# A maximum in three bf16 parts, a router with turned operands, and a subtraction moved from GpSimd to VectorE

### What is the reference?

```python
log_D = log_fg_mat + ig[:, None, :]
max_log_D = jnp.max(log_D, axis=-1, keepdims=True)
D_mat = jnp.exp(log_D - max_log_D)
...
scores = jax.nn.softmax(x @ router_w.T, axis=-1)
topk_w, topk_idx = jax.lax.top_k(scores, K)
...
s = jax.nn.silu(x @ shared_gate) * (x @ shared_up) @ shared_down
return (y + s).reshape(orig_shape)
```

### Which lines change?

The maximum is kept in three bf16 parts (at partitions 0, 32 and 64) instead of two fp32r parts, and the selector is bf16: VectorE makes the second part in two steps and then the third. The router's weights become the stationary operand, padded to 128 columns, and the tokens move, 256 at a time; ScalarE copies the 32 rows of logits out, and two fp32 matmuls against `pair_ident` add the two halves and turn them back to one token per partition. The rest of each shared activation is subtracted by VectorE instead of GpSimd, at set places in its list.

```diff
@@ -105,14 +105,15 @@
         before_b = sb("before_b", [P, P], BF16)
         ones_b = sb("ones_b", [P, P], BF16)
         mask_b = sb("mask_b", [P, P], BF16)
-        head_sel = sb("head_sel", [P, NH, P], F32R)
+        head_sel = sb("head_sel", [P, NH, P], BF16)
         expert_no = sb("expert_no", [P, E])
         expert_row = sb("expert_row", [P, E])
         part_no = sb("part_no", [P, 1])
         minus_half = sb("minus_half", [P, ST])
 
         gate_wT = sb("gate_wT", [P, 2 * DC, FG + NH])
-        router_wT = sb("router_wT", [P, DC, 2 * E], F32R)
+        router_wT = sb("router_wT", [P, DC, P], F32R)
+        pair_ident = sb("pair_ident", [2 * E, E])
         gate_bias = sb("gate_bias", [P, 1])
         ln_row = sb("ln_row", [P, D])
         g_col = sb("g_col", [P, 2])
@@ -148,7 +149,8 @@
         key_max = sb("key_max", [FG + NH, S])
         key_log = sb("key_log", [P, 2, ST, NH])
         max_row = sb("max_row", [NH, S])
-        max_parts = sb("max_parts", [FG + NH, 2, S], F32R)
+        max_rest = sb("max_rest", [FG + NH, S])[FG:, :]
+        max_parts = sb("max_parts", [P, 2, S], BF16)
         max_log = sb("max_log", [P, ST, NH])
         norm_floor = sb("norm_floor", [P, 2, ST, NH])
         scores = area[1][:, 2 * ST * NH * VW:].rearrange("p (a n) -> p a n", a=4)
@@ -169,6 +171,7 @@
         rows = x2n[0:E].rearrange("p a j d -> p (a j) d")
         gate_rows, router_rows = rows[:, 0:3, :].rearrange("p a d -> p (a d)"), rows[:, 3, :]
         x2nT = sb("x2nT", [P, 2, DC, S], F32R)
+        logit_row = sb("logit_row", [2 * E, S])
         logits = sb("logits", [P, ST, E])
         top8 = sb("top8", [P, ST, 8])
         top8_at = sb("top8_at", [P, ST, 8], U32)
@@ -448,14 +453,14 @@
                 const(g.memset(before_b[:], 1.0))
                 const(g.memset(ones_b[:], 1.0))
                 const(g.memset(mask_b[:], 0.0))
-                const(g.memset(head_sel[:].bitcast(F32), 0.0))
+                const(g.memset(head_sel[:], 0.0))
                 const(g.memset(v_aug[:], 1.0))
                 const(g.memset(taken[:], 0.0))
-                const(g.memset(max_parts[:].bitcast(F32), 0.0))
+                const(g.memset(max_parts[:], 0.0))
                 select(identb[:], 1.0, ALU.not_equal, 0, 1, [[-1, P]])
                 select(before_b[:], 0.0, ALU.is_gt, 0, -1, [[1, P]])
                 select(mask_b[:], MASK, ALU.is_ge, 0, -1, [[1, P]])
-                for part in range(2):
+                for part in range(3):
                     select(head_sel[:], 1.0, ALU.not_equal, -FG * part, 1, [[-1, NH], [0, P]])
                 const(g.iota(expert_no[:], pattern=[[1, E]], base=0, channel_multiplier=0,
                              allow_small_or_imprecise_dtypes=True))
@@ -507,12 +512,6 @@
             def x2_stats(b):
                 rstd(b, x2_var_made, x2_var, x2_rstd, x2_rstd_made)
 
-            def keep(b, m):
-                pool.wait_ge(sh_hi_made.sem, sh_hi_made.upto(b.n, m + 1))
-                apart(pool)
-                g.tensor_tensor(sh_actT[:, 1, m, :], sh_act[:, m % 2, :], sh_actT[:, 0, m, :], ALU.subtract
-                                ).then_inc(sh_lo_made.sem, 1)
-
             def split_shared():
                 pool.wait_ge(weights_in.sem, weights_in.upto(N_SHARED - 1))
                 g.tensor_tensor(sh_flat[:, 0, :], sh_in, one[:, :].to_broadcast([P, 2 * EW]), ALU.mult
@@ -537,35 +536,23 @@
 
             def step(t, ahead=True, front=True, attend=True, route=True, rest=True):
                 N, F, A, G, H = t + 2, t + 1, t, t + -1, t + -2
-                if rest:
-                    keep(H, 1)
                 if route:
                     h_stats(G)
-                if rest:
-                    keep(H, 2)
                 if route:
                     x2_stats(G)
-                if rest:
-                    keep(H, 3)
                 if rest and route:
                     scatter(H)
                 if front:
                     values(F)
                 if ahead:
                     stats(N)
-                if route:
-                    keep(G, 0)
 
             def drain(G, H):
 
-                keep(H, 1)
                 h_stats(G)
                 x2_stats(G)
-                keep(H, 2)
-                keep(H, 3)
                 scatter(H)
                 scatter(G)
-                keep(G, 0)
 
             stats(Item(0, 0))
             other_constants()
@@ -717,6 +704,10 @@
                 s.activation(decay[:, k, S:TRI], MB[k][:, S:TRI], ACT.Exp,
                              bias=key_log[:, b.par, 1, h:h + 1], scale=-1.0).then_inc(decay_made.sem, 1)
 
+            def router(b):
+                act.wait_ge(router_made.sem, router_made.upto(b.n))
+                s.copy(logit_row[:, :], SM[0:2 * E, 0:S]).then_inc(logit_row_made.sem, 1)
+
             def top(b):
                 act.wait_ge(gap_made.sem, gap_made.upto(b.n))
                 s.activation(gap_exp[:, :], gap[:, :], ACT.Exp).then_inc(gap_exp_made.sem, 1)
@@ -784,6 +775,7 @@
                 if front:
                     max_hi(F)
                 if route:
+                    router(G)
                     shared(G, 0)
                     keep(G, 0)
                     shared(G, 1)
@@ -880,7 +873,7 @@
                 last = tr(SM[:, (3 * DC + c) * 16:(3 * DC + c + 1) * 16],
                           router_rows[:, c * P:(c + 1) * P], ident[0:E, 0:E])
             last.then_inc(wT_made.sem, 1)
-            pe.wait_ge(wT_copied.sem, 6)
+            pe.wait_ge(wT_copied.sem, 7)
 
             def turn_tile(src):
                 for c in range(DC):
@@ -950,7 +943,7 @@
                 pe.wait_ge(row_step.sem, row_step.upto(b.n))
                 pe.wait_ge(decay_made.sem, decay_made.upto(b.n, h - 1))
                 for at, n in ((0, S), (S, P)):
-                    mm(MB[k][:, at:at + n], head_sel[0:FG + NH, h, :], max_parts[:, b.par, S - n:S],
+                    mm(MB[k][:, at:at + n], head_sel[0:3 * FG, h, :], max_parts[0:3 * FG, b.par, S - n:S],
                        start=True, stop=False)
                     last = mm(MB[k][:, at:at + P], identb[:, :], mask_b[:, :], start=False, stop=True)
                 last.then_inc(max_spread.sem, 1)
@@ -986,12 +979,20 @@
                 pe.wait_ge(place_step.sem, place_step.upto(b.n - 1, 1))
                 if front:
                     pe.wait_ge(gates_read.sem, gates_read.upto(b.n + 2))
+                for c in range(DC):
+                    for part in range(2):
+                        last = mm(SM[:, 0:S], router_wT[:, c, :], x2nT[:, part, c, :],
+                                  start=(c + part == 0), stop=(c == DC - 1 and part == 1))
+                last.then_inc(router_made.sem, 1)
+
+            def logits_pe(b):
+                pe.wait_ge(wT_copied.sem, 9)
+                pe.wait_ge(logit_row_made.sem, logit_row_made.upto(b.n))
+                apart(pe)
                 for j in range(ST):
-                    for c in range(DC):
-                        for part in range(2):
-                            last = mm(SM[:, j * 2 * E:(j + 1) * 2 * E], x2nT[:, part, c, j * P:(j + 1) * P],
-                                      router_wT[:, c, :], start=(c + part == 0), stop=(c == DC - 1 and part == 1))
-                last.then_inc(router_made.sem, 1)
+                    last = mm(SM[:, j * E:(j + 1) * E], logit_row[:, j * P:(j + 1) * P], pair_ident[:, :],
+                              start=True, stop=True)
+                last.then_inc(logits_turned.sem, 1)
 
             def shared(b, m):
                 pe.wait_ge(shared_in.sem, shared_in.upto(0))
@@ -1082,6 +1083,7 @@
                     pv(A, 6)
                     pv(A, 7)
                 if route:
+                    logits_pe(G)
                     shared(G, 1)
                 if front:
                     columns(F, route)
@@ -1198,8 +1201,10 @@
             for k in range(2):
                 v.tensor_copy(gate_wT[:, :, k * FG:k * FG + NH], pe_w[:, 0:2 * DC, k * NH:(k + 1) * NH]
                               ).then_inc(wT_copied.sem, 1)
+            v.memset(router_wT[:, :, :].bitcast(F32), 0.0).then_inc(wT_copied.sem, 1)
+            dve.wait_ge(wT_copied.sem, 3)
             v.tensor_copy(router_wT[:, :, 0:E], pe_w[:, 3 * DC:4 * DC, :]).then_inc(wT_copied.sem, 1)
-            dve.wait_ge(wT_copied.sem, 3)
+            dve.wait_ge(wT_copied.sem, 4)
             v.tensor_tensor(router_wT[:, :, E:2 * E], pe_w[:, 3 * DC:4 * DC, :], router_wT[:, :, 0:E], ALU.subtract
                             ).then_inc(wT_copied.sem, 1)
 
@@ -1210,8 +1215,10 @@
             dve.wait_ge(act_const.sem, 1)
             v.tensor_scalar(ln_row[:, :], ln_row[:, :], tanh_g[:, 0:1], None, ALU.mult
                             ).then_inc(wT_copied.sem, 1)
-            dve.wait_ge(wT_copied.sem, 7)
+            dve.wait_ge(wT_copied.sem, 8)
             dve.wait_ge(pool_const.sem, FIRST_CONSTS)
```

(34 more changed lines are left out.)

### What does the profiler show before the change?

One profiled execution on the slowest core, in us unless ns is written; L12 is line 12 of the kernel. 1 busy time (PEld: TensorE's weight loads), 2 busy tenths in 40 slices (PEclk: granted clock), 3 DMA queues, 4 the chain that ended last, 5 costly groups with the idle time before them and its releaser, 6 DMA issues.

```text
span 1297.7 us, 23994 instructions
## 1 busy us (share of the span) xinstructions
PE 1111.2 (86%) x6643; PEld 912.9 (70%) x6644; DVE 749.3 (58%) x1940; ACT 387.6 (30%) x852; POOL 478.2 (37%) x368
## 2 busy tenths in 40 slices
PE   3099999999999999999999876999999999999000
PEld 2066888888888888888888764788888888887000
DVE  2835667676677677676667634544444444444365
ACT  1132344443343344343343101233232322322000
POOL 3700021222213220322122335366656657700675
PEclk9565899999999999999999978999999999999555
DMA  6010010111001110111000244555564645331798
GB/s 206 17 48 33 1 64 4 66 65 65 32 32 65 65 59 6 65 48 49 12 23 34 82 168 143 192 173 183 162 194 162 203 153 178 129 113 65 217 301 265
DMA packets 57849, 134.37 MB, mean 104 GB/s; under 512 B 7088, under 2 KB 7088, under 8 KB 57808
## 3 DMA queue, kind: packets, MB, share of 16 engines
q0 software_dynamic: 17472, 59.78, 14.1%
q1 hardware_dynamic: 26128, 48.51, 11.4%
q10 hardware_dynamic: 14208, 25.57, 5.5%
HBM read 83.23 MB, written 50.59 MB: 103 GB/s over the span
## 4 chain that ended last, share of the span: by engine, by line
PE 84%; DVE 6%; DMA 6%; issue 2%; ACT 1%; POOL 1%; DVEq 0%; POOLq 0%; ACTq 0%
PE bank L1141 18%; PE bank L1006 15%; PE bank L1159 9%; PE bank L1017 7%; PE bank L953 6%; PE bank L921 5%; PE bank L944 4%; DMA area<-routed_y,y_at 4%; PE bank L887 4%; PE bank L955 3%; PE bank L1129 3%; PE bank L992 2%; PE bank L966 2%; PE bank L968 2%; PE bank L965 2%
## 5 line engine op out<-in xcount | busy, mean ns | idle before, releaser
L1141 PE MATMUL bank<-w_ring,x2nT 128*128 x960 | 243.7, 403 | 7.1 <-DVE x2nT L1624 7.0
L1006 PE MATMUL bank<-x2nT,w_ring 128*128 128x256 f32 x1536 | 206.3, 293 | 3.2 <-DVE sh_act L1426 3.2
L1141 PEld LDWEIGHTS bank<-w_ring,x2nT 128*128 128x128 f32 x960 | 175.7, 190 | 46.8 <-issue 11.8
L1006 PEld LDWEIGHTS bank<-x2nT,w_ring 128*128 128x128 f32 x1536 | 195.6, 199 | 3.8 <-issue 3.6
L492 POOL DMA_INDIRECT routed_x<-x2n,slot_u x64 | 63.2, 988 | 250.8 <-DVE slot_u L1418 236.2
L1159 PE MATMUL bank<-w_ring,sh_actT 128*128 x480 | 125.4, 396 | 2.3 <-DVE sh_actT L1619 2.3
L513 POOL TENSOR_TENSOR sh_actT<-sh_act,sh_actT 128x256 fp32r<-128x256 f32 x64 | 46.8, 732 | 203.8 <-ACT sh_actT L732 203.8
L609 POOL TENSOR_TENSOR w_ring<-area,one 128x3072 fp32r<-128x3072 f32 x14 | 74.2, 5303 | 114.5 <-PE bank L1159 114.5
L1606 DVE SCALAR_TENSOR_TENSOR ctxT<-ctxT,bank 128x256 f32<-128x256 f32 x80 | 33.7, 421 | 142.5 <-ACT ctxT L834 142.5
L1159 PEld LDWEIGHTS bank<-w_ring,sh_actT 128*128 128x128 f32 x480 | 90.0, 188 | 24.3 <-issue 3.0
L1017 PE MATMUL bank<-w_ring,sh_actT 128*128 128x512 f32 x384 | 102.4, 418 | 2.3 <-DVE sh_act L1426 1.4
(11 more groups left out here) (192 smaller groups left out, 2007.7 us busy)
## 6 DMA issues: line engine op xcount, KB each, us to landing
x2n<-routed_x SPq DMA_DIRECT2D x80, 256.0 KB, 2.7
routed_y<-cs_in ACTq DMA_DIRECT2D x80, 256.0 KB, 2.1
base_out<-in_x_dram SPq DMA_DIRECT2D x16, 512.0 KB, 4.8
cs_in<-in_ctx_dram SPq DMA_DIRECT2D x16, 512.0 KB, 3.5
area<-n_L_ffn_expert_gate_dram POOLq DMA_DIRECT2D x16, 512.0 KB, 4.1
area<-in_L_ffn_expert_up_dram POOLq DMA_DIRECT2D x16, 512.0 KB, 5.8
area<-n_L_ffn_expert_down_dram POOLq DMA_DIRECT2D x16, 512.0 KB, 7.1
out_dram<-area SPq DMA_DIRECT2D x32, 256.0 KB, 4.3
```

The source lines that it names most:

```text
L1006: last = mm(GU[m][:, at:at + S], w[:, w_part, c, m * P:(m + 1) * P], x2nT[:, x_part, c, :], start=(c + p == 0), stop=(c == DC - 1 and p == 2))
L1141: last = mm(bank[2 + t.par][:, :], xtT[:, x_part, t.par, c * P:(c + 1) * P], w_gu[:, bass.ds(slot, 1), w_part, c, :].rearrange("p a i -> p ...
```

### How long did it take before?

| what | value |
|---|---|
| median of 3 runs | 1300.96 us (1299.69 to 1302.8) |
| the profiled execution | 1299.23 us, span 1297.7 us |
| granted TensorE clock, mean | 0.913 |
| PE busy | 1111.2 us, 86% |
| DVE busy | 749.3 us, 58% |
| ACT busy | 387.6 us, 30% |
| POOL busy | 478.2 us, 37% |

### What did the forecast say?

The prediction took TensorE to bound the kernel. From 1301 us it took 65 for the spread maximum and 10 for the router and added 6 for new waits: 1232 us, range 1215 to 1254.

### What happened to the run time?

Change in run time: -5.4%.

The changed kernel takes 1230.51 us (median of 4 runs, 1228.84 to 1234.02) beside 1301.88 us for the kernel before (4 runs): a ratio of 0.9455, interval 0.9427 to 0.9482. The profiled execution took 1231.0 us, with a span of 1229.5 us beside 1297.7.

The account below looks back on a forecast made before the run.

Parts of the forecast that it names:

- TensorE sets the pace: Attention stage: TensorE bounds the kernel, busy for all 200.00 us of a 200 us stretch; one batch takes 41.54 us.
- A head's spread falls from 0.84 to 0.33 us: Spread maximum on TensorE: all-bf16 matmuls save 0.51 us a head, 65 us over 8 heads in 16 batches.
- gaps where fp32r and bf16 matmuls alternate: Spread maximum on TensorE: a head's 0.84 us includes gaps between alternating types, which all-bf16 should run without.
- The router saves 0.6 us a batch: Router on TensorE: 1.8 us becomes about 1.0 plus 0.2 for turning the logits back; 10 us saved in all.
- VectorE stays off the path, new waits cost 6 us: VectorE gains 2.5 us a batch, 85% busy, off the path; 0.4 us a batch allowed for new waits, 6 us.
- the slower way: VectorE keeps its idle 12.7 us a batch and adds 2.5: 1341 us; slower by over 0.2% had chance 0.02.
- 16 equal batches: Whole kernel: the head saving was counted over 16 batches, 65 us in all.
- the 0.41 us of the prediction: VectorE's added subtractions, four for shared activations and two for the maximum: 0.41 us each, 2.5 us a batch.

### Why was the prediction right in its time, and where its steps missed?

The prediction was 1232 us and the kernel took 1230.51. The main cause is the one it named: the maximum in bf16 parts. With that part alone the kernel took 1242.62 us beside 1302.11, which is 59.5 us of the 71.4. But two large errors in the rest cancelled, a pause at each turn of VectorE's loop that cost 22.2 us and a gain at the start of some 17 us, and two smaller ones in the sizes of the savings. That the number came within 2 us is in part luck.

**TensorE sets the pace: right.** It was busy for 200.00 of 200 us before. (A step is the work of one batch of 256 tokens.) A step in which VectorE's loop does not branch back fell from 41.56 to 36.96 us, 4.6 us less; forecast were 4.7 less 0.4 for new waits.

**A head's spread falls from 0.84 to 0.33 us: right in kind, a little small.** This is TensorE's work to spread one head's running maximum over all partitions and add the causal mask, four matmuls. Two heads went from 1.68 to 0.55 us, 0.56 us a head, 72 us over 128 heads instead of the 65 forecast.

**The reason given, gaps where fp32r and bf16 matmuls alternate: wrong in what alternates.** With the causal mask in fp32r as well, so that the type no longer changes, a head took 1.08 us instead of 0.84 and the kernel 1342.12 us. Two things cost, and the traces of that kernel and of the kernel before tell them apart at the mask's matmul (128 rows, 128 columns). Its type: 0.17 us in fp32r and 0.07 in bf16, when the same transposes of 128 rows follow. And the number of rows: 0.26 and 0.16 us when the selector's operands of 40 rows follow, 0.09 us more in either type. The changed kernel has 96 rows in place of 40, as the three parts lie at partitions 0, 32 and 64, and there a mask matmul ahead of them takes 0.06 us. So part of the gain comes from the change between 40 and 128 rows that went, which the prediction did not have: 0.28 us of the 1.13 us that a pair of heads saved, for three of its mask matmuls, and by an estimate from these rows about 0.6 us if the four selector matmuls each paid the same 0.09. That was not isolated. Short operands alone are not slow in fp32r: the router's matmuls of 32 columns took 0.11 us each before, 16 in 1.81 us. Weight loads show the type's price too, 0.18 us for an fp32r one of the spread and 0.10 for a bf16 one. The Trainium skill (TensorE: Matmul & The Clock Gate, Weight-path perf modes) says that the fast load of weights applies to full 128-column weights that are not fp32; the two load times agree with it.

**The router saves 0.6 us a batch: too large.** The eight matmuls of 256 columns took 1.05 us as forecast, down from 1.81, but the small matmuls that turn the logits back took 0.54 us, not 0.2. That leaves 0.2 us a batch, 3.5 us in all. With the maximum and the router together the kernel took 1237.61 us, 5.0 us less than with the maximum alone, with overlapping intervals.

**VectorE stays off the path, new waits cost 6 us: wrong.** Its 87% share did little harm: with its loop written out, the steps ran at an even 36.98 us, and the 44.1 us a batch of the slower way that the prediction named, VectorE keeping all its idle time, did not come. But its loop, two steps long, now pauses 3.7 to 4.5 us at each of the four turns at which it branches back, where it paused 0.5 us. At the turn looked at, TensorE then idles 3.83 us, and its granted clock is near half (0.56 to 0.58) for some 10 us after. With the loop written out and nothing else changed the kernel took 1208.29 us instead of 1230.51: 22.2 us are lost to the turns. The pause comes from where the loop's code lies: 16 idle semaphore increments ahead of the loop of the kernel before brought pauses of 3.3 to 3.8 us there and 10.6 us in all (1310.34 beside 1299.74). A queue that fetches instructions moved 39 packets instead of 19, about 5 more a turn, and between 260 and 600 us 18 instead of none. So the loop's code, which was not fetched again before, is now fetched anew at each turn, and a packet starts within each pause. The Trainium skill (Runtime: NRT & Kernel Launch, Instruction fetch mechanics) says that a taken branch whose target is outside the code at hand waits for a fetch; the pauses and packets agree. Its figure, two blocks of 256 instructions at hand, did not carry. By the counts of the compiled programs a loop that ends at instruction 732 did not pause and one that ends at 743 did, which would put the end of a block between them; with 120 idle increments ahead of it the changed kernel's loop would lie within two such blocks, but it paused all the same, and the kernel took 1233.9 us.

**The start gained more than its share: missed.** The prediction took 16 equal batches. Step 3 began at 162.04 us instead of 193.00, 31.0 us earlier, where three steps at 4.6 make 13.8. The windows of the start show a higher clock; first the kernel before, then the changed one (TensorE's clock is the third column from the end, 1.00 being 2.4 GHz):

```profile
60.00:90.00 30.00, 26.43 (x102) 18.59 (x103) 9.44 (x22) 8.63 (x19) 2.47 (x2) 0.51 0.21 71
90.00:120.00 30.00, 25.56 (x117) 18.99 (x117) 17.98 (x49) 12.09 (x26) 2.02 (x4) 0.61 0.00 1
120.00:150.00 30.00, 27.22 (x161) 22.89 (x157) 13.19 (x36) 8.54 (x16) 2.46 (x4) 0.77 0.11 36
```

```profile
60.00:90.00 30.00, 22.18 (x151) 18.50 (x153) 18.15 (x48) 13.81 (x29) 3.31 (x3) 0.78 0.21 71
90.00:120.00 30.00, 25.73 (x190) 21.89 (x187) 23.87 (x62) 14.21 (x32) 3.06 (x4) 0.89 0.10 36
120.00:150.00 30.00, 30.00 (x236) 25.71 (x234) 25.12 (x77) 13.59 (x34) 1.53 (x2) 1.00 0.00 1
```

TensorE got its upper level earlier. The 17.2 us beyond the 13.8 are put down to that, which no run here shows by itself. With the maximum alone step 3 began at 166.43 us, so most of it comes with the maximum; why the clock rose sooner was not isolated.

The account of the two spans, with the 4.6 us of one step taken for all: 16 steps are 73.6, plus 17.2 at the start, less 22.4 in the eight steps of the loop between its first step and its last turn (336.0 us before, 321.6 after, instead of 36.8 less), make 68.4 us; the spans differ by 68.2.

### What carries over to other kernels?

Price matmuls from start-to-start times, by type and by what follows them: a matmul of 128 columns took 0.17 us in fp32r and 0.07 in bf16 where the number of rows stayed at 128, and 0.09 us more where 40 rows came next. Where two such kinds take turns, three bf16 parts over 96 rows (0.06 us a matmul) are worth the extra vector work. Time a step of a pipelined loop away from its turns and compare it with the average: the difference is the price of the turn. After any edit to an engine's list, even one ahead of its loop, look at the first instruction of the loop for idle time with no releaser and at the packets of the instruction queue; where both jumped, write the loop out.

### What did the runs show of the hardware that was not expected?

- Two matmuls in a row whose operands have different numbers of rows can cost 0.09 us more than two with the same. The mask's matmul over 128 rows took 0.16 us ahead of 40 rows and 0.07 ahead of 128 in bf16, 0.26 and 0.17 in fp32r. Ahead of 96 rows (bf16) it took 0.06 us, but ahead of 64 rows 0.15 us in the same, changed kernel (415.73 to 415.88).
- VectorE's branch back cost 0.5 us with a loop of 377 instructions at 355 to 732 of its program, and 3.3 to 3.8 us with the same loop at 371 to 748; loops at 363 to 743, 375 to 772 and 495 to 892 paused 3.5 to 4.8 us. The counts are those of the compiled program, which the traces do not show.
- A wait of 3.83 us on TensorE was followed by some 10 us at a granted clock of 0.56 to 0.58, so the pauses on VectorE cost more than their own length: 22.2 us for four of 16.3 us in sum. With the 16 increments in the kernel before, where a step is longer, pauses of 14.2 us instead of 2.0 cost 10.6 us.
- The subtraction of 128 x 256 took VectorE 0.41 us alone but 1.69 us where GpSimd copied 128 x 1024 at the same time (GpSimd's copy ran from 394.10 to 395.15 us). The mean over 64 was 0.67 us, beside the 0.41 us of the prediction. The Trainium skill (SBUF — State Buffer, SBUF: two separate sides) says that a VectorE operation with two SBUF inputs and a GpSimd operation that reads SBUF exclude each other on a shared pair of ports for a whole instruction; the row agrees in that the subtraction ends 0.29 us after the copy. The page also says that whichever starts first has the ports; by the records the subtraction starts 0.35 us ahead of the copy, so that half is not borne out here:

```profile
393.75 1.69 DVE L1444 TENSOR_TENSOR sh_actT<-sh_act,sh_actT 128x256 fp32r<-128x256 f32 x1
...
405.39 0.41 DVE L1444 TENSOR_TENSOR sh_actT<-sh_act,sh_actT 128x256 fp32r<-128x256 f32 x1
```
